# Unread products ahead of twelve TensorE parts at the end of a two-branch attention kernel

### What does this kernel compute?

```
for i in range(DEPTH):            # 6
    x = attn_layer(shift_tokens(x), Wqkv[i], q_scale[i], k_scale[i], Wo[i]) + x
    x = ffn_layer(shift_tokens(x), ln_g[i], ln_b[i], W1[i], b1[i], W2[i], b2[i]) + x
...
s = causal_attention(xn, Wq, Wk, Wv, Wo, bo)
g = silu(layers(xn))
x = x + s * g
```

### What does the change do?

Ahead of twelve parts (by kind, job and part number) TensorE multiplies one bf16 tile of the mask constants with 512 columns of the same constants, one to eight times, into the projection bank `pj[:, 0]`. Nothing reads the result. Ahead of such a part it first waits until all value copies out of the projection banks, those of job 23 included, are done. It is 44 products in all.

```diff
+FILLS = {
+    ("pv", 22, 0): 3,
+    ("turnp", 22, 1): 2,
+    ("pv", 22, 1): 1,
+    ("turnp", 23, 0): 4,
+    ("wide", 22, 0): 3,
+    ("pv", 23, 0): 3,
+    ("pv", 23, 1): 4,
+    ("wide", 23, 0): 8,
+    ("up", 23, 0): 3,
+    ("down", 23, 0): 6,
+    ("out", 24, 0): 5,
+    ("out", 24, 1): 2,
+}
...
+            def fill(part):
+
+                if part in FILLS:
+                    pe.wait_ge(v_ready, 2 * NJOBS)
+                for _ in range(FILLS.get(part, 0)):
+                    mm(pj[:, 0, :], causal[:, 0, 0, :], causal[:, 0, :, :].rearrange("p a c -> p (a c)"), start=True, stop=True)
+
             for kind, n, i in plan("pe"):
                 l, t = n // TT, n % TT
+                fill((kind, n, i))
...
             for c in range(2):
+                fill(("out", NJOBS, c))
                 pe.wait_ge(gated, c + 1)
```

### Where does the old version spend its time?

One profiled execution on the slowest core, in us unless ns is written; L12 is line 12 of the kernel. 1 busy time (PEld: TensorE's weight loads), 2 busy tenths in 40 slices (PEclk: granted clock), 3 DMA queues, 4 the chain that ended last, 5 costly groups with the idle time before them and its releaser, 6 DMA issues.

```text
span 518.6 us, 22525 instructions; the slowest of 8 cores (513.7 to 518.6 us)
## 1 busy us (share of the span) xinstructions
PE 486.7 (94%) x9310; PEld 356.1 (69%) x9310; DVE 408.3 (79%) x731; ACT 349.4 (67%) x669; POOL 324.4 (63%) x361
## 2 busy tenths in 40 slices
PE   4799898899999999999999999999999999999973
PEld 2467675466776777777777777767777777667872
DVE  2635457788999889988999889998998989988323
ACT  2335434666777778777787778777787787687533
POOL 3012224777778678876788667886678876776210
PEclk9979999999999999999999999999999999999778
DMA  8600000116112202131321213211232101211000
GB/s 221 220 3 3 2 3 1 32 43 193 29 41 83 85 23 64 44 121 47 102 69 44 77 71 107 83 43 40 100 115 84 43 23 55 86 42 45 3 1 22
DMA packets 14901, 32.58 MB, mean 63 GB/s; under 512 B 2256, under 2 KB 3664, under 8 KB 14544
## 3 DMA queue, kind: packets, MB, share of 16 engines
q1 hardware_dynamic: 14800, 31.13, 19.2%
HBM read 19.07 MB, written 0.26 MB: 37 GB/s over the span
## 4 chain that ended last, share of the span: by engine, by line
PE 78%; DVE 7%; issue 5%; ACT 4%; POOL 3%; POOLq 0%; ACTq 0%; DVEq 0%
PE front L988 22%; PE tp L1065 8%; PE tq L1000 8%; PE so L1056 7%; PE front L1088 6%; PE so L1024 5%; PE so L890 5%; PE tp L1038 4%; PE front L1096 3%; DVE rots L698 3%; PE so L1017 2%; PE front L838 2%; PE front L852 1%; POOL rots L405 1%; PE tp L906 1%
## 5 line engine op out<-in xcount | busy, mean ns | idle before, releaser
L988 PE MATMUL front<-wattn,x 128*128 128x512 f32 x288 | 146.5, 603 | 2.6 <-DVE rots L698 2.2
L413 POOL TENSOR_TENSOR rots<-rots,rn 128x512 f32<-128x512 f32 x96 | 99.1, 1043 | 54.8 <-DVE rn L722 51.3
L405 POOL TENSOR_TENSOR rots<-rots 128x512 f32<-128x512 f32 x96 | 120.8, 1276 | 3.7 <-DVE rots L698 3.7
L698 DVE TENSOR_TENSOR rots<-front,ltable 128x1024 f32<-128x1024 f32 x96 | 114.9, 1217 | 1.0 <-PE tq L1000 0.5
L425 POOL TENSOR_TENSOR p<-p,rinv 128x512 f32<-128x512 f32 x48 | 50.0, 1042 | 45.6 <-DVE rinv L754 45.6
L540 ACT ACTIVATE sq<-front 128x512 f32<-128x512 f32 x96 | 57.3, 597 | 21.3 <-PE front L988 21.1
L1056 PEld LDWEIGHTS so<-pT,vbuf 64*64 64x64 f32 x3072 | 50.9, 138 | 23.7 <-ACT pT L573 21.9
L435 ACT ACT_TABLE_LOAD x47 | 60.3, 1283 | 1.6 <-PEq L1182 0.8
L1000 PE MATMUL tq<-ident,rots 128*128 128x128 f32 x384 | 60.2, 280 | 0.1
L706 DVE TENSOR_REDUCE n<-sq 128x16 f32<-128x1024 f32 x48 | 58.3, 1215 | 0.4
L1056 PE MATMUL so<-pT,vbuf 64*64 64x32 f32 x3072 | 56.3, 223 | 1.8 <-ACT pT L573 1.8
(11 more groups left out here) (136 smaller groups left out, 826.0 us busy)
## 6 DMA issues: line engine op xcount, KB each, us to landing
vbuf<-vbuf SPq DMA_DIRECT2D x48, 192.0 KB, 2.4
wattn<-in_wattn SPq DMA_DIRECT2D x20, 256.0 KB, 3.7
wattn<-in_wattn SPq DMA_DIRECT2D x2, 1664.0 KB, 11.5
wffn<-in_wffn SPq DMA_DIRECT2D x6, 537.5 KB, 5.7
wattn<-in_wattn SPq DMA_DIRECT2D x6, 512.0 KB, 5.6
vbuf<-vbuf SPq DMA_DIRECT2D x36, 64.0 KB, 2.2
wattn<-in_wattn SPq DMA_DIRECT2D x4, 384.0 KB, 4.5
vbuf<-in_mask SPq DMA_DIRECT2D x1, 864.0 KB, 7.7
```

The costliest lines, as they stand in the source:

```text
L405: nc.gpsimd.tensor_tensor(own, own, other, ALU.add).then_inc(added, 1)
L413: nc.gpsimd.tensor_tensor(r3, r3, rn[:, n % 2, at:at + H // 2].unsqueeze(2).broadcast_to([128, H // 2, DH]), ALU.mult).then_inc(normed, 1)
L698: nc.vector.tensor_tensor(rots[:, qk::2, part].rearrange("p k (h d) -> p k h d", d=DH), src.unsqueeze(1).broadcast_to([128, 2, H // 2, DH] ...
L988: mm(pj[:, i % 2, :], x[:, 128 * t:128 * t + 128], wattn[:, l % 2, 512 * i:512 * i + 512], start=True, stop=True).then_inc(proj_ready, 1)
```

### How fast was the old version?

| what | value |
|---|---|
| time, median of 3 | 521.34 us (521.04 to 521.47) |
| the profiled execution's own time | 520.36 us |
| span of its slowest core (core 1) | 518.6 us |
| spans of cores 0 to 7 | 514.0, 518.6, 515.5, 513.9, 516.0, 514.0, 513.7, 517.5 us |
| mean granted clock of cores 0 to 7 | 0.989, 0.976, 0.983, 0.989, 0.983, 0.986, 0.986, 0.978 |
| TensorE busy (core 1) | 486.7 us, 94% |
| VectorE / ScalarE / GpSimd busy | 408.3 / 349.4 / 324.4 us |
| share of TensorE in the chain that ended last | 78% |

### Did it help?

Run time went down by 0.98%.

The kernel with the unread products takes 516.03 us (median of 4, 515.45 to 516.79) against 521.19 us before (median of 4, 520.93 to 521.47). The ratio is 0.9902, 95% interval 0.9885 to 0.9919: 5.2 us less. The profiled execution took 515.45 us; its slowest core, now core 2, has a span of 513.7 us against 518.6.

The account below looks back on a forecast made before the run. TensorE's products at a lowered clock were taken to bound the last two jobs. Core 1 gains 5.9 less 0.7, so 5.2 us; another core may end last, so 4.4 us off gives 516.9 us, range 513.8 to 520.4.

Parts of the forecast that it names:

- its rivals: Last two jobs: the gain comes from the added wait (516 us), any instruction (515 to 516 us) or the last stage.
- the bound of the last two jobs: Last two jobs: TensorE's products lie on the path at a lowered clock; "up" takes 2.91 us against 1.47 earlier.
- The first low stretch: Core 1, 8 us at clock 0.55 and 0.60: filling gaps gives back up to 3.4 us, 2.8 counted.
- The second: Core 1, clock 0.50 in 500 to 504 us: keeping the clock gives about 2.8 us, half in the "up" products.
- the "up" half: "Up" products in the later dip: half of the about 2.8 us expected back there.
- The other half: Later dip, outside the "up" products: the rest of the about 2.8 us expected back there.
- The last part: Last products of the kernel: 0.3 us gained if the clock is kept.
- The overruns of the products over their gaps: Gaps of the last two jobs: added products overrun some by 0.1 to 0.2 us each, costing 0.7 us in all.
- Its price of a product: Each added bf16 product of 512 columns: 0.22 us at full clock, 0.43 at half; 44 take 9.5 us.
- The other cores: Cores other than core 1: fewer or cheaper dips, ending up to 4.9 us sooner, gaining perhaps 2 to 3 us.
- The prediction's way to a slower kernel: Last 24 fills: the clock falls nevertheless, they take 0.43 us each, end about 524 us; chance of slower 0.09.

### Why was the prediction right, and which of its terms were off?

**The cause.** The kernel is 5.2 us faster (521.19 to 516.03 us) because the unread products keep TensorE's granted clock at full speed through the last two jobs, where TensorE's real work is on the path. Before, on the slowest core, there were two low stretches: one at about 480 to 487 us (clock 0.55 and 0.60 in two windows of 4 us) and one at about 497 to 504 us (0.50 from 500 to 504 us). After, the clock is 1.00 in all of these windows, and the "up" products on the path take 1.56 us instead of 2.91. The chip runs separate this from its rivals. With the added waits alone and no products the kernel took 521.13 us, as before. With products of 64 columns in place of 512 it took 518.59 us, and six of eight cores still had the second low stretch. With the first 20 products alone it took 517.46 us, with the last 24 alone 520.78, beside 520.76 us for the kernel before in the same set of runs.

The records by core say the same. In the profiled executions of the three kernels with nothing in the early gaps (before, waits alone, last 24 products alone), 6 of 24 core records had the first low stretch and all 24 the second. In the three with at least the first 20 full products, 0 of 24 had either. For the first stretch, which most cores lack before as well, the start of the tail matters: the six are among the seven records of such kernels whose last projection starts 475.1 to 476.1 us into the span, and of the records with the first 20 products five start in that range and none has it (seen in the traces afterwards, not forecast). The Trainium skill states the mechanism in "TensorE: Matmul & The Clock Gate", section "Part 1: The HAM clock gate (the "warmup" mystery)": a block on the chip sets the clock by how busy TensorE has been recently, with two levels, and activity releases the throttle. The runs here agree with the direction and with the two levels (whole windows at 0.50 and at 1.00).

**Step by step.** The tail is the stretch from the start of the last projection to the end of the last transpose, by the timeline of TensorE.

- The prediction put the bound of the last two jobs at TensorE's half clock and expected the unread products to hold it up. That was right, on all eight cores. Only one core of eight had the first low stretch before, all had the second.
- The first low stretch was counted at 2.8 us of a ceiling of 3.4. It was worth 2.7 us: `score` 0 of job 23 came 11.57 us behind the start of the last projection before, 8.89 after.
- The second was counted at 2.8 us, half of it in the "up" products, and gave 2.3: the next part of the tail of the slowest core before, up to the start of `down` of job 22, went from 18.30 to 15.98 us. All of it came in the three groups ahead of that `down`, by their starts: `pv` 1.86 to 1.07 us, "up" 2.70 to 1.40, `wo` 2.53 to 2.28. So the "up" half was sized about right. The other half fell short at `wo`: its products took 0.75 us less (2.70 to 1.95), but `down` behind it now waits 0.33 us for VectorE's `ffbuf`, where it waited for nothing at the half clock.
- The last part, behind that start, was counted at 0.3 us and gave 0.4 (10.65 to 10.23 us).
- The overruns of the products over their gaps were counted at 0.7 us. This is the term that was mis-sized most. Two cores of the run with 64-column products kept the full clock up to `down` of job 22 and reached it after 24.75 us; with the full products it is 24.85 us. That is 0.10 us for the first 20 products. Behind it, from `down` of job 22 to `down` of job 23, the kernel takes 6.69 or 6.70 us with 17 products in the gaps, and as much without them on the four cores that kept the full clock that far with the first 20 products alone. The prediction had added up overruns of 0.1 to 0.2 us at single gaps; most of that did not arrive at the end. Its price of a product, 0.22 us, was right (0.216 measured), though a quarter of the 1.02 us that it started from is 0.26. The errors partly cancelled: 5.9 less 0.7 gives 5.2 us for that core, and its tail became 40.52 - 35.10 = 5.4 us shorter.
- The other cores were said to gain 2 to 3 us. Their tails fell from 37.7 to 38.7 us to 35.1 us, so by 2.6 to 3.6 us.
- The prediction took 4.4 us off the slowest core, as a core with a late start might come last. That happened: core 2, whose tail starts at 475.92 us after an early low stretch (clock 0.74 between 26 and 39 us), ends last in the profiled execution after, and the slowest span fell by 4.9 us. The forecast of 516.9 us is 0.9 us above the measured 516.03.
- The prediction's way to a slower kernel, that the clock falls all the same and the last 24 products run at 0.43 us each, did not come about. With the idle time that the change leaves (0.33 us ahead of one `down`, 0.44 us ahead of one `turnp`, 1.5 us in the whole tail) the clock stayed at 1.00. A different excess is real, however: with all counts doubled the clock stays full too, and the tail is 41.8 us against 35.1, longer than any core had before the change.

**Why both halves are needed.** The first 20 products alone leave the late gaps empty; a low stretch then falls into the last part and costs up to 2.0 us there. The last 24 alone come behind the costly stretches. The metric is the slowest of eight cores, so one core with the first low stretch (tail of 40.7 us in that run) is enough to take the whole gain away. Filling all gaps also removed most of the differences between cores: tails from 37.7 to 40.5 us became 35.07 to 35.10 us.

What stays open: why a core with the same gaps has the first low stretch in one execution and not in another, and how little work would still be enough in each gap. Between 64 and 512 columns nothing was run.

### What carries over to other kernels?

Where TensorE is on the path but waits in short gaps, compare one group's duration in the stretch with the same group's elsewhere; a ratio of about two, with a granted clock of 0.5 in the windows, is time that mostly comes back if the gaps are filled with harmless work; what another engine then holds up does not. Size each filling to its gap, in the row's own idle time, since twice as much cost more here (6.7 us of tail) than the low clock did on the slowest core (5.4 us). Fill every gap up to the end of the stretch, since a filling that stops early only moves the fall, and judge it on all cores, as the slowest sets the time.

### What did the runs show of the hardware that was not expected?

- Nearly the same busy time does not give the same clock. Between 476 and 480 us TensorE was busy 2.79 us on core 1 before, and on core 4 also; behind it core 1 had 0.55 and 0.60, core 4 had 1.00 and 1.00. Core 4 came to the same work 0.85 us earlier, and the moment seems to count: of the 24 core records with nothing in the early gaps, seven start the last projection 475.1 to 476.1 us into the span, and six of these have the first low stretch; of the 17 that start it earlier or later none has. This was read from the traces afterwards and no run set the moment, so its cause is open.
- Once low, the clock can stay low for a while although the engine is busy: on core 1 before TensorE was busy for the whole 8 us from 480 to 488 us, and 6.8 us of them were at half clock (the loss is 0.45 x 4 + 0.40 x 4 = 3.4 us, at 0.5 for each us).
- Little work in the gaps had part of the effect: with 64-column products (three of them 0.25 us busy) no core of eight had the first low stretch, but six had the second, and the other two a later one.
- A semaphore wait that is already met is not quite free on TensorE: with the waits alone and no products, the last part of the tail, which holds five of them, is 0.2 us longer than before (10.85 to 10.87 us against 10.65), though the value copy that they wait for ends some 28 us ahead of it.
